# A three-layer block on one core: logits in another PSUM bank, attention's preparation spread over more steps, the copy of the values on ScalarE

## The chip, the core and the metric

The kernel runs on one core of a Trainium2 chip. The metric is device time in microseconds (us), the median of several runs. Its engines are TensorE (PE, with weight loads shown apart as PEld), VectorE (DVE), ScalarE (ACT), GpSimd (POOL) and SyncE (SP, which here only issues DMAs).

## What is computed

The input x is 16 sequences of 512 tokens with 128 features. Three layers follow each other, each on a layer-normalised copy of x:

```python
x = x + 0.5 * ffn(layernorm(x))     # experts, first layer
x = x + attention(layernorm(x))     # 16 heads of 8, causal, ALiBi
x = x + 0.5 * ffn(layernorm(x))     # experts, second layer, same weights
```

`ffn` routes each token to 2 of 8 experts (each a 128 x 128 matrix): logits by a matmul, the two largest, a softmax over them, and a place of the token in its expert's queue (a running count over the sequence); tokens beyond the capacity of 193 are dropped. The kernel computes all eight experts for every token and multiplies the products by gates, which are zero where an expert was not picked or its queue was full.

## The kernel before

x stays in SBUF from start to end. The five engines run their own programs and meet at semaphores only.

**An expert step** (`expert_layer`, `step` of each part, lines 158 to 645) does sequence b and prepares the next two. PE: `turn_h(b+1)` transposes the normalised sequence into one bank (`hT_ps`, line 277); the first of four pairs of expert products (`experts_lo` line 303 into one of four banks, `experts_hi` line 310 into one of two); `logits(b+1)` (line 286); the other three pairs; `places(b+1)` (lines 293 and 295). Logits and places lie in two halves of one bank, `route_ps`, so `logits(b+1)` waits until DVE has read the places of b, which is the last routing instruction of b (the gates, line 553). DVE adds experts 0 to 3 to x (line 561, 16 instructions a step); between these it does the statistics of b+2 (lines 476, 483, 490, 495) and nine pieces of routing for b+1 (`route`, line 503), at positions fixed by `ROUTE_AFTER`: the copy of the logits (line 509) early in the step, the picks (line 532) in its middle, the gates at its end. ScalarE normalises b+2 (line 352), copies the transposes (line 360), takes an exponential for the gates (line 364) and scales experts 4 to 7 (line 374); POOL sums those (lines 426, 433, 440) and takes the root for the layer norm (line 419).

**The first layer's program** is a hardware loop with two steps in its body up to step `EARLY_FROM`, and written out step by step from there. In the written-out steps the first attention sequences are prepared: `EARLY` (line 664) lists for a step and one of three positions in it which pieces run there: statistics, normalisation, transposes, the projections to q and k, and their splits into bf16 parts, the k splits of sequence 0 on DVE, the q splits on POOL. Those that use the PSUM bank 7 (`side_ps`, the same bank as the first layer's `hT_ps`) go through `EARLY_SIDE`. `AttentionGuard.side` makes PE wait before them until that bank's transposes have been copied.

**An attention step** (`attention`, `walk`, line 850) does one sequence in four groups of four heads. PE computes scores twice: by query for the maxima (`take_max_scores`, lines 964 and 967, a ring of three banks, read by DVE's reductions, line 1198) and by key for the exponentials (line 987, another ring of three, read by ScalarE, line 1077); POOL masks the diagonal blocks (line 1158); PE weighs the values (line 1004). `SIDE_WORK` places the projections and the output between them, one after the other in bank 7. `project_v` (line 1023, third group, after its fifth unit) computes the values of the next sequence, and DVE copies them to SBUF (line 1233).

**The end** of attention overlaps the second layer's first step; the second layer is again a loop of two steps, with its last three steps written out. Loops are named by their lines: 1381 (first layer), 1390 (attention), 1404 (second layer).

## Time and profile before

| | |
|---|---|
| three runs | 838.26, 829.43, 835.84 us (median 835.84) |
| profiled execution, device time | 830.55 us |
| its span | 828.8 us |
| first expert layer, about | 0 to 166 us |
| attention, about | 166 to 680 us |
| second expert layer, about | 680 to 829 us |
| busy | PE 94%, DVE 90%, ACT 76%, POOL 65% |
| mean granted PE clock | 0.986 |

In a row of the timeline the idle time before an instruction and what ended it stand in brackets; a busy PE is not a PE at its peak, since matmuls overlap. A group row gives the busy time, the mean of one instruction, and the idle time before.

### The profile page before, as it was taken

How to read it: one execution, taken by the hardware profiler on the slowest of the kernel's cores; microseconds unless marked ns; L12 is line 12 of the kernel's file. 1: busy time of each engine (PE TensorE's matmuls, PEld its weight loads, DVE VectorE, ACT ScalarE, POOL GpSimd, SP SyncE). 2: the span in 40 equal slices, each digit the busy share in tenths (PEclk: the TensorE clock that was granted, in tenths of full speed). 3: DMA queues.
4: the chain of work that ended last, by engine and by line, in shares of the span. 5: the costliest groups of instructions: out<-in, count | busy, mean ns of one | idle time of the engine just before them, and what ended most of it. 6: DMA issues, size and time to landing. Idle time of an engine off the chain costs nothing.

```text
span 828.8 us, 23658 instructions
## 1 busy us (share of the span) xinstructions
PE 780.3 (94%) x6498; PEld 380.8 (46%) x6498; DVE 746.7 (90%) x2543; ACT 629.5 (76%) x1529; POOL 539.0 (65%) x838
## 2 busy tenths in 40 slices
PE   3999999989999999999999999999999998999997
PEld 2545544434444444454454454444444444445443
DVE  4899989989999999999999999999999848999996
ACT  2777777626888888888888888888878766677775
POOL 3787877865567566567567567467453336878887
PEclk9999999977999999999999999999999999999999
DMA  6700000332333233233233233233231000010011
GB/s 172 133 0 0 0 1 20 112 133 93 107 118 105 90 118 106 86 115 108 83 115 111 81 115 115 77 115 117 80 120 36 2 1 15 26 38 25 25 38 39
DMA packets 54969, 62.02 MB, mean 75 GB/s; under 512 B 5696, under 2 KB 48576, under 8 KB 54784
## 3 DMA queue, kind: packets, MB, share of 16 engines
q1 hardware_dynamic: 54912, 61.33, 23.2%
q8 instruction: 27, 0.44, 0.2%
q14 instruction: 30, 0.25, 0.1%
HBM read 31.70 MB, written 29.36 MB: 74 GB/s over the span
## 4 chain that ended last, share of the span: by engine, by line
PE 53%; DVE 16%; issue 7%; POOL 3%; ACT 2%; DVEq 1%; POOLq 0%; ACTq 0%
PE bank L1004 17%; PE bank L964 11%; DVE att_neg_max L1198 8%; PE bank L987 6%; PE bank L1019 4%; PE bank L1043 2%; PE bank L1023 2%; DVE x L561 2%; PE bank L303 2%; PE bank L310 2%; PE bank L967 2%; POOL moe_rstd L419 1%; DVE x L1241 1%; PE bank L1034 1%; PE bank L1017 1%
## 5 line engine op out<-in xcount | busy, mean ns | idle before, releaser
L1198 DVE TENSOR_REDUCE att_neg_max<-bank 128x1 bf16<-128x512 f32 (+3 forms) x704 | 407.9, 637 | 23.7 <-PE bank L967 20.2
L1077 ACT ACTIVATE att_probs<-bank 128x512 f32<-128x512 f32 x640 | 346.8, 596 | 64.1 <-PE bank L987 62.9
L1158 POOL TENSOR_SCALAR_AFFINE_SELECT att_probs<-att_probs 128x512 f32<-128x512 f32 x256 | 159.3, 634 | 201.1 <-ACT att_probs L1077 200.8
L987 PE MATMUL bank<-att_q_st,att_k_st 53*128 53x512 bf16 (+3 forms) x1024 | 210.6, 302 | 1.1 <-ACT att_probs L1077 1.1
L374 ACT ACTIVATE moe_scaled<-bank,moe_gates 128x128 f32<-128x128 f32 x512 | 145.2, 370 | 62.8 <-PE bank L310 57.0
L964 PE MATMUL bank<-att_k_st,att_q_st 51*128 51x384 bf16 (+2 forms) x768 | 180.3, 280 | 6.1 <-DVE att_neg_max L1198 4.6
L1004 PE MATMUL bank<-att_probs,att_v 128*32 128x512 f32 (+3 forms) x2048 | 177.3, 441 | 1.0 <-POOL att_probs L1158 0.4
L561 DVE SCALAR_TENSOR_TENSOR x<-bank,moe_gates,x 128x128 f32 (+1 forms) x512 | 160.4, 339 | 16.6 <-PE bank L303 15.7
L967 PE MATMUL bank<-att_k_st,att_q_st 64*128 64x128 bf16 x1024 | 159.3, 220 | 0.1
L964 PEld LDWEIGHTS bank<-att_k_st,att_q_st 51*128 51x128 bf16 x768 | 70.9, 95 | 177.5 <-DVE att_neg_max L1198 123.9
L303 PE MATMUL bank<-moe_we,moe_hT 128*128 128x512 f32 x256 | 134.2, 606 | 0.8 <-DVE x L1241 0.8
L310 PE MATMUL bank<-moe_we,moe_hT 128*128 128x512 f32 x256 | 131.8, 596 | 0.5 <-ACT moe_scaled L374 0.5
L426 POOL TENSOR_TENSOR moe_part<-moe_scaled 128x256 f32<-128x256 f32 x128 | 94.0, 734 | 42.6 <-ACT moe_scaled L374 39.6
L967 PEld LDWEIGHTS bank<-att_k_st,att_q_st 64*128 64x128 bf16 x1024 | 85.9, 96 | 0.6 <-DVE att_neg_max L1198 0.4
L310 PEld LDWEIGHTS bank<-moe_we,moe_hT 128*128 128x128 f32 x256 | 48.8, 191 | 62.4 <-issue 57.1
L987 PEld LDWEIGHTS bank<-att_q_st,att_k_st 53*128 53x128 bf16 x1024 | 68.6, 94 | 8.7 <-ACT att_probs L1077 5.4
L1004 PEld LDWEIGHTS bank<-att_probs,att_v 128*32 128x32 f32 x2048 | 47.5, 108 | 46.6 <-issue 25.9
L440 POOL TENSOR_TENSOR x<-x,moe_part 128x128 f32 (+1 forms) x128 | 59.5, 465 | 13.0 <-DVE x L561 12.9
L303 PEld LDWEIGHTS bank<-moe_we,moe_hT 128*128 128x128 f32 x256 | 43.9, 192 | 31.6 <-issue 22.5
L433 POOL TENSOR_TENSOR moe_part<-moe_part 128x128 f32<-128x128 f32 x128 | 58.0, 453 | 0.2
L352 ACT ACTIVATE moe_hn<-x,moe_nmr,moe_rstd 128x128 f32 (+1 forms) x120 | 49.4, 494 | 8.8 <-DVE moe_nmr L495 8.8
L419 POOL TENSOR_TENSOR moe_rstd<-moe_veps,f_consts 128x4 f32<-128x4 f32 x32 | 32.5, 1016 | 21.0 <-DVE moe_veps L490 20.0
(83 smaller groups left out, 859.0 us busy)
## 6 DMA issues: line engine op xcount, KB each, us to landing
qk_parts<-att_parts SPq DMA_DIRECT2D x32, 384.0 KB, 2.5
att_q_st<-qk_parts SPq DMA_DIRECT2D x64, 192.0 KB
att_k_st<-qk_parts SPq DMA_DIRECT2D x64, 192.0 KB
qk_parts<-att_parts SPq DMA_DIRECT2D x32, 256.0 KB, 2.1
x<-in_L_attn_x SPq DMA_DIRECT2D x16, 256.0 KB, 2.8
qk_parts<-att_parts SPq DMA_DIRECT2D x32, 128.0 KB, 1.7
out<-x SPq DMA_DIRECT2D x16, 256.0 KB, 2.3
moe_we<-in_L_ffn_We SPq DMA_DIRECT2D x1, 512.0 KB, 4.9
```

Source lines behind the costliest of these rows:

```text
L303: nc.tensor.matmul(lo_ps[t][:], hT[par][:, t * P:(t + 1) * P], we[:, 0:HE, :], start=True, stop=True).then_inc(lo_out, 1)
L310: nc.tensor.matmul(hi_ps[t % 2][:], hT[par][:, t * P:(t + 1) * P], we[:, HE:E, :], start=True, stop=True).then_inc(hi_out, 1)
L374: ins = nc.scalar.activation(scaled[t % 2][:, e, :], hi_ps[t % 2][:, e, :], ACT.Copy, scale=gates[par][:, t, HE + e:HE + e + 1])
L426: nc.gpsimd.tensor_tensor(part2[t % 2][:], scaled[t % 2][:, 0:2, :], scaled[t % 2][:, 2:4, :], ALU.add).then_inc(part_step, 1)
L561: nc.vector.scalar_tensor_tensor(out=xt(b, t), in0=lo_ps[t][:, e, :], scalar=gates[par][:, t, e:e + 1], in1=xt(b, t), op0=ALU.mult, op1=AL ...
L964: nc.tensor.matmul(max_ps[m % RING][:, at:at + width - P], q_st[par][low:low + FAR_ROW, r, i * P:(i + 1) * P], k_st[par][low:low + FAR_ROW ...
L967: mm = nc.tensor.matmul(max_ps[m % RING][:, at + width - P:at + width], q_st[par][low:low + SIDE, r, i * P:(i + 1) * P], k_st[par][low:low ...
L987: mm = nc.tensor.matmul(exp_ps[m % RING][:, c:c + S - j * P], k_st[par][low:low + FINE_ROW, r, j * P:(j + 1) * P], q_st[par][low:low + FIN ...
L1004: mm = nc.tensor.matmul(pv_ps[VW * hh:VW * (hh + 1), j * P:S], v[par][:, j, 4 * half_at + hh, ab, :], probs[g % 2][:, n, c:c + S - j * P], ...
L1077: nc.scalar.activation(probs[g % 2][:, n, :], exp_ps[m % RING][:], ACT.Exp).then_inc(exp_done, 1)
L1158: nc.gpsimd.affine_select(out=view, in_=view, compare_op=ALU.is_ge, fill=0.0, base=0, pattern=[[0, 4], [1, P]], channel_multiplier=-1).the ...
L1198: nc.vector.tensor_reduce(neg_max[par][:, g // 2, g % 2, heads[0]:heads[0] + len(heads), i], max_ps[m % RING][:, 0:len(heads) * width].rea ...
```

## The change

Five edits:

- **Banks.** The logits go into the first 32 columns of the transposes' bank; the places have `banks[ROUTE]` alone. `logits` loses its wait for the gates. `turn_h(b+1)`, which overwrites the logits of b, gets a wait for DVE's copy of them. Places, gates and `ROUTE_AFTER` stay as they are.
- **Side work in the first layer.** As the attention's pieces use that bank too, `AttentionGuard.side` gets a second wait: for DVE's copy of the logits of the running step.
- **Schedule.** `EARLY_FROM` goes from 9 to 5, so the loop of the first layer has two iterations in place of four and eleven steps are written out. The pieces are spread over steps 5 to 15: the four normalisations of a sequence, which ran as one piece, are four pieces in different positions; `turn_h1` goes from step 15 to step 13.
- **Bias.** PE's wait for `bias_ready` moves from right behind the bias matmul to the first use of the bank after it.
- **Values.** `project_v`'s result is copied by ScalarE, with the waits that DVE's copy had.

The diff, cut to its core; behind the bias hunk stand ScalarE's side work (VectorE's loses the same copy), then the first layer's guard and the attention's.

```diff
-    route_ps = banks[guard.ROUTE][:, 0:2 * T * E].rearrange("p (a t e) -> p a t e", a=2, e=E)
+    logits_ps = hT_ps[:, 0:T * E].rearrange("p (t e) -> p t e", e=E)
+    places_ps = banks[guard.ROUTE][:, 0:T * E].rearrange("p (t e) -> p t e", e=E)
...
         def turn_h(b, par):
             if after(b, 0):
                 pe.wait_ge(hT_copied, b)
+                pe.wait_ge(route_step, (b - 1) * RT + 1)
...
         def logits(b, par):
             pe.wait_ge(hT_copied, b + 1)
-            if after(b, 0):
-                pe.wait_ge(route_step, b * RT)
...
-EARLY_FROM = 9
-EARLY = {(9, 1): ["statistics0"], (9, 2): ["aggregate0"], (9, 3): ["add_eps0", "take_root0"],
-         (10, 1): ["shift_mean0"], (10, 2): ["normalise0"], (10, 3): ["spread"],
-         (11, 1): ["bias", "turn_h0"], (11, 3): ["project_q"],
-         (12, 1): ["project_k"], (12, 2): ["split_q0", "split_k0"], (12, 3): ["split_q1", "split_k1"],
-         (13, 1): ["split_q2", "split_k2"], (13, 2): ["statistics1"], (13, 3): ["split_q3", "split_k3"],
-         (14, 1): ["aggregate1"], (14, 2): ["add_eps1", "take_root1"], (14, 3): ["shift_mean1"],
-         (15, 1): ["normalise1", "add_bias"], (15, 3): ["turn_h1"]}
+EARLY_FROM = 5
+EARLY = {(5, 1): ["spread"], (5, 3): ["bias"], (6, 1): ["statistics0"], (6, 3): ["aggregate0"],
+         (7, 1): ["add_eps0", "take_root0"], (7, 3): ["shift_mean0"],
+         (8, 1): ["normalise0_0"], (8, 2): ["normalise0_1"], (8, 3): ["normalise0_2"], (9, 1): ["normalise0_3"],
+         (9, 2): ["turn_h0"], (9, 3): ["statistics1"], (10, 1): ["aggregate1"], (10, 2): ["project_q"],
+         (10, 3): ["split_q0", "add_eps1", "take_root1"], (11, 1): ["shift_mean1"], (11, 2): ["project_k"],
+         (11, 3): ["split_q1", "split_k0"], (12, 1): ["normalise1_0"], (12, 2): ["normalise1_1", "split_k1"],
+         (12, 3): ["normalise1_2", "split_q2"], (13, 1): ["normalise1_3", "split_k2"], (13, 2): ["turn_h1", "split_q3"],
+         (14, 1): ["split_k3"], (15, 2): ["add_bias"]}
...
                     nc.tensor.matmul(side_ps[:, 0:D], bv_cols[:], w["wo"][:], start=True,
                                      stop=True).then_inc(bias_out, 1)
-                    pe.wait_ge(bias_ready, 1)
                 elif what in EARLY_SIDE:
                     guard.side(step)
+                    if what == "turn_h0":
+                        pe.wait_ge(bias_ready, 1)
...
+            if what == "project_v":
+                if after(b, 0):
+                    act.wait_ge(pv_out, b * GROUPS)
+                nc.scalar.activation(
+                    v[1 - par][:].rearrange("p t r s c -> p t r (s c)").rearrange(
+                        "p t r (k c) -> p t r k c", c=VS)[:, :, :, 0:4:3, 0:HD],
+                    side_ps[:].rearrange("p (t r s c) -> p t r s c", t=T, s=2, c=HD), ACT.Copy).then_inc(side_read, 1)
...
     def turn_h(self, b):
+        if isinstance(b, int) and b == EARLY_FROM + 2:
+            self.nc.tensor.wait_ge(self.att.sems["bias_ready"], 1)
...
     def side(self, step):
         self.nc.tensor.wait_ge(self.moe1["hT_copied"], min(step + 2, NSEQ))
+        self.nc.tensor.wait_ge(self.moe1["route_step"], min(step + 1, NSEQ - 1) * 12 + 1)
```

## Rows read from the trace of the kernel before

**Rows 1.** The page's first part: busy time and share of PE.
```profile
PE 780.3 (94%) x6498; PEld 380.8 (46%) x6498; DVE 746.7 (90%) x2543; ACT 629.5 (76%) x1529; POOL 539.0 (65%) x838
```

**Rows 2.** Windows: length, busy of PE, PEld, DVE, ACT, POOL, granted clock, DMA.
```profile
46.48:64.32 17.84, 17.39 (x66) 8.81 (x64) 16.91 (x100) 13.25 (x46) 14.50 (x27) 1.00 0.00 0
...
180.00:192.00 12.00, 11.53 (x66) 5.08 (x64) 11.51 (x23) 4.43 (x10) 0.00 (x0) 0.50 0.35 115
...
420.35:451.26 30.91, 30.27 (x343) 14.58 (x343) 29.13 (x61) 26.26 (x53) 19.11 (x27) 1.00 0.30 103
```

**Rows 3.** Timeline of DVE, two loop steps: start, length, line, tiles, [idle before].
```profile
82.14 0.17 DVE L553 SCALAR_TENSOR_TENSOR moe_gates<-bank,moe_gw 128x32 f32<-128x32 f32 x1
...
91.32 0.18 DVE L553 SCALAR_TENSOR_TENSOR moe_gates<-bank,moe_gw 128x32 f32<-128x32 f32 x1
...
94.00 0.18 DVE L509 COPY moe_L<-bank 128x32 f32<-128x32 f32 x1
...
94.34 0.68 DVE L495 SCALAR_TENSOR_TENSOR moe_nmr<-moe_mean_var,moe_rstd 128x4 f32<-128x4 f32 x1 [0.17 <-POOL moe_rstd L419]
...
99.95 0.17 DVE L553 SCALAR_TENSOR_TENSOR moe_gates<-bank,moe_gw 128x32 f32<-128x32 f32 x1
```

**Rows 4.** Timelines of PE and PEld in those steps: places, then the logits' weights.
```profile
88.94 0.19 PE L293 MATMUL bank<-moe_picks,bf_consts 128*128 128x32 bf16 x1 [0.21 <-DVE moe_picks L532]
...
91.55 0.97 PEld L286 LDWEIGHTS bank<-moe_wrT,moe_hT 128*128 128x128 f32 x8 [0.90 <-DVE moe_gates L553]
```

**Rows 5.** Timeline of DVE, three unrolled steps of the second layer: gates.
```profile
800.48 0.17 DVE L553 SCALAR_TENSOR_TENSOR moe_gates<-bank,moe_gw 128x32 f32<-128x32 f32 x1
...
809.09 0.17 DVE L553 SCALAR_TENSOR_TENSOR moe_gates<-bank,moe_gw 128x32 f32<-128x32 f32 x1
...
817.18 0.17 DVE L553 SCALAR_TENSOR_TENSOR moe_gates<-bank,moe_gw 128x32 f32<-128x32 f32 x1
```

**Rows 6.** Timeline of DVE, steps 10 to 14 of the first layer.
```profile
116.52 0.17 DVE L536 TENSOR_SCALAR moe_den<-moe_egap 128x4 f32<-128x4 f32 x1 [0.73 <-ACT moe_egap L364]
...
122.82 0.35 DVE L561 SCALAR_TENSOR_TENSOR x<-bank,moe_gates,x 128x128 f32<-128x128 f32 x1 [1.61 <-PE bank L303]
...
133.12 0.35 DVE L561 SCALAR_TENSOR_TENSOR x<-bank,moe_gates,x 128x128 f32<-128x128 f32 x1 [1.37 <-PE bank L303]
...
160.32 0.17 DVE L553 SCALAR_TENSOR_TENSOR moe_gates<-bank,moe_gw 128x32 f32<-128x32 f32 x1
```

**Rows 7.** Groups of DVE's instructions, 99.98 to 160.32 us: the preparation's.
```profile
L1210 DVE BATCH_NORM_STATS2 att_bn<-x 128x6 f32<-128x128 f32 x8 | 1.7, 272 | 0.0
...
L1263 DVE COPY att_bv_cols<-att_bv_col 128x128 f32<-128x128 f32 x1 | 0.2, 221 | 0.0
```

**Rows 8.** Timeline of PE, end of the first layer.
```profile
163.42 0.63 PE L1017 MATMUL bank<-f_consts,att_hn 128*128 128x128 f32 x4
...
167.77 1.13 PE L1019 MATMUL bank<-att_hT,att_wk 128*128 128x512 f32 x2 [0.78 <-ACT att_qk L1101]
...
168.83 0.33 PE L964 MATMUL bank<-att_k_st,att_q_st 51*128 51x384 bf16 x1
```

**Rows 9.** Timeline of DVE, third quarter of an attention step.
```profile
423.18 0.69 DVE L1233 COPY att_v<-bank 128x512 f32<-128x512 f32 x1 [0.24 <-PE bank L1023]
...
423.79 2.08 DVE L1198 TENSOR_REDUCE att_neg_max<-bank 128x1 bf16<-128x384 f32 x4
```

**Rows 10.** Timeline of PE, the same stretch.
```profile
423.28 0.22 PE L967 MATMUL bank<-att_k_st,att_q_st 64*128 64x128 bf16 x1
...
424.43 0.22 PE L967 MATMUL bank<-att_k_st,att_q_st 64*128 64x128 bf16 x1
...
428.65 0.23 PE L1029 MATMUL bank<-bf_consts,att_neg_max 128*32 128x128 bf16 x1 [0.53 <-DVE x L1241]
```

**Rows 11.** Timeline of ScalarE, the same stretch.
```profile
423.42 1.08 ACT L1077 ACTIVATE att_probs<-bank 128x512 f32<-128x512 f32 x2 [0.52 <-PE bank L987]
...
424.75 1.08 ACT L1077 ACTIVATE att_probs<-bank 128x512 f32<-128x512 f32 x2 [0.24 <-PE bank L987]
```

More of the change, by code:

```diff
@@ L282, in logits @@
             pe.wait_ge(hT_copied, b + 1)
-            if after(b, 0):
-                pe.wait_ge(route_step, b * RT)
             for t in range(T):
-                mm = nc.tensor.matmul(route_ps[:, 0, t, :], hT[par][:, t * P:(t + 1) * P], wrT[:],
+                mm = nc.tensor.matmul(logits_ps[:, t, :], hT[par][:, t * P:(t + 1) * P], wrT[:],
                                       start=True, stop=True)
@@ L292, in places @@
             pe.wait_ge(route_step, b * RT + PICKED)
-            nc.tensor.matmul(route_ps[:, 1, :, :], consts.before_b, picks[:], start=True, stop=False)
+            nc.tensor.matmul(places_ps[:], consts.before_b, picks[:], start=True, stop=False)
             for s in range(1, T):
-                mm = nc.tensor.matmul(route_ps[:, 1, s:T, :], consts.ones_b, picks[:, 0:T - s, :],
+                mm = nc.tensor.matmul(places_ps[:, s:T, :], consts.ones_b, picks[:, 0:T - s, :],
                                       start=False, stop=(s == T - 1))
@@ L508, in route @@
                 dve.wait_ge(logits_out, b + 1)
-                nc.vector.tensor_copy(L[:], route_ps[:, 0]).then_inc(route_step, 1)
+                nc.vector.tensor_copy(L[:], logits_ps[:]).then_inc(route_step, 1)
             elif n == 1:
@@ L552, in route @@
                     dve.wait_ge(scaled_done, (b - 1) * T)
-                nc.vector.scalar_tensor_tensor(out=gates[par][:], in0=route_ps[:, 1], scalar=float(CAP),
+                nc.vector.scalar_tensor_tensor(out=gates[par][:], in0=places_ps[:], scalar=float(CAP),
                                                in1=gw[:], op0=ALU.is_lt, op1=ALU.mult).then_inc(
@@ L1090, in side @@
         def side(b, par, half, what):
-            if what in ("project_v", "output", "turn_o0", "turn_o1"):
+            if what in ("output", "turn_o0", "turn_o1"):
                 return
             act.wait_ge(turned, use(b, what))
+            if what == "project_v":
[5 more added lines that the diff above has]
+                    side_ps[:].rearrange("p (t r s c) -> p t r s c", t=T, s=2, c=HD), ACT.Copy).then_inc(side_read, 1)
             if what == "turn_h":
@@ L1133, in early @@
                     act.wait_ge(ops.weights_in, ops.N_WEIGHTS)
+                    act.wait_ge(ops.v_set, ops.N_V)
                     nc.scalar.activation(bq_scaled[:], bq_col[:], ACT.Copy, scale=HD ** -0.5).then_inc(bias_scaled, 1)
                     act.wait_ge(bias_scaled, 1)
-                elif what[:-1] == "normalise":
-                    for t in range(T):
-                        normalise(int(what[-1]), int(what[-1]), 0, f"normalise{t}")
+                elif what[:-3] == "normalise":
+                    normalise(int(what[-3]), int(what[-3]), 0, "normalise" + what[-1])
                 elif what in EARLY_SIDE:
@@ L1228, in side @@
         def side(b, par, half, what):
-            if what == "project_v":
-                dve.wait_ge(turned, use(b, what))
-                if after(b, 0):
-                    dve.wait_ge(pv_out, b * GROUPS)
-                nc.vector.tensor_copy(
-                    v[1 - par][:].rearrange("p t r s c -> p t r (s c)").rearrange(
-                        "p t r (k c) -> p t r k c", c=VS)[:, :, :, 0:4:3, 0:HD],
-                    side_ps[:].rearrange("p (t r s c) -> p t r s c", t=T, s=2, c=HD)).then_inc(side_read, 1)
-            elif what == "output":
+            if what == "output":
                 dve.wait_ge(turned, use(b, what))
@@ L1277, in attention @@
     return Stage(sync_part(), tensor_part(), scalar_part(), gpsimd_part(), vector_part(),
-                 {"side_read": side_read, "max_read": max_read, "exp_done": exp_done, "pv_read": pv_read,
+                 {"side_read": side_read, "bias_ready": bias_ready, "max_read": max_read, "exp_done": exp_done, "pv_read": pv_read,
                   "use": use, "NM": NM, "NE": NE, "HALVES": HALVES})
```

## The prediction

> **What bounds the kernel now.** I read the page first, then the windows, and then the timelines engine by engine. The page gives PE 94% [rows 1], which is an average over stages with different limits, so each stage is read by itself.
>
> In an expert step DVE and PE are both near full: of a loop iteration of 17.84 us (two steps) DVE is busy 16.91 and PE 17.39 [rows 2]. Which one sets the pace is seen in who waits. PE waits for DVE twice a step, at the places for the picks (0.21 us) and at the logits for the gates (the weight loads stand 0.90 us) [rows 4]. DVE waits for the root from POOL, 0.17 us, and for nothing of PE's [rows 3]. So DVE, with POOL's root in its loop, sets the pace, and PE's waits show slack.
>
> The hardware loop costs something too. Two loop steps take 99.95 - 82.14 = 17.81 us from gates to gates [rows 3]; in the written-out steps of the second layer one takes 809.09 - 800.48 = 8.61, and the last but one, which has no statistics, 817.18 - 809.09 = 8.09 [rows 5]. An iteration thus pays 17.81 - 2 x 8.61 = 0.59 us for going round.
>
> Where attention is prepared, steps 9 to 14 take 160.32 - 99.95 = 60.37 us from gates to gates [rows 3, 6]. Written out and with nothing added they would take 5 x 8.61 + 8.09 = 51.1. The preparation costs 9.2 us. Of that DVE's own pieces are at most 6.8: ten groups, the first 1.7 and the last 0.2 [rows 7]. The rest are waits: 0.73 behind ScalarE, where four normalisations in a row delay the exponential, 1.61 and 1.37 for products that PE starts late because side work and the wait for the bias stand ahead of them [rows 6]. These three are 3.7 us; 1.3 of them cost nothing, as the step's usual small waits are gone then.
>
> In an attention step PE is busy 30.27 of 30.91 us, DVE 29.13, ScalarE 26.26 [rows 2]. Here PE is the bound, and it waits visibly in one place, 0.53 us before the transposes of line 1029, behind DVE's addition of the output [rows 10].
>
> **The change, part by part.** *Logits' bank.* In each step the wait for the gates goes. It stands on PE, which is not the pace. What is late next is DVE's picks: PE gets to the places sooner and waits there longer. The step can fall only by what DVE idles; I take 0. Bounds: DVE idles 0.93 in two steps [rows 2], and with all of it gone in some 14 pairs that is 13 us of gain. A loss would need `turn_h`'s new wait to bind; DVE copies the logits at 94.00 [rows 3], and the transposes that overwrite them stand behind the next places, a step after 88.94 [rows 4], so 0 there.
>
> *Loop.* Two iterations of the first loop become four written-out steps: 2 x 0.59 = 1.2 us gained; between 0, if written-out code costs as much, and 1.2.
>
> *Preparation.* The same DVE pieces run, 6.8 us. They now lie in nine steps instead of five, and each of these has DVE's 0.17 wait [rows 3], which an added piece can fill: 6.8 - 9 x 0.17 = 5.3. The three waits go: the normalisations come one at a time, PE no longer stands still behind the bias, and side work lies ahead of the third pair of products and not the second, which DVE needs later. New is PE's wait for the copy of the logits. That copy ends 94.00 + 0.18 = 94.18 in a plain step, 5.2 us after the places' start at 88.94; PE has behind the places four transposes, three pairs' worth of products less one and the logits, about as much. So PE stands some tenths in front of each of the four later pieces, and up to 1.1 us of projection follow (length in rows 8). Nothing of this is in DVE's way, since the third pair is read late in the step; but it pushes the last products, the scaling and with it POOL's root. I put 1.2 us on all of it. Excess afterwards 5.3 + 1.2 = 6.5, so 9.2 - 6.5 = 2.7 gained. Bounds: all side work hidden, 9.2 - 5.3 = 3.9 gained; or all of PE's side work in the path, with two projections of 1.1 and two sets of transposes of 0.6 [rows 8], so 6.8 + 3.4 = 10.2 and 1.0 lost. The value lies nearer the first, as PE's waits in rows 4 are slack.
>
> *End of the layer.* From the last gates (160.32) to the first scores of attention (168.83) 8.5 us pass [rows 6, 8]. The transposes that start at 163.42 and delay the last pair to 163.88 go out of it: 0.46. The second projection waits 0.78 for ScalarE's copy of the first [rows 8]; ScalarE no longer normalises four tiles in this step, so it comes sooner. Together between 0.46 and 1.24; I take 1.0. The q and k splits end later in the layer than now, but their transfers still have several us before the first scores.
>
> *Values.* DVE loses a copy of 0.69 us, 16 times. At most that is 11.0 us. But the copy lies in a hole: PE spends that time on the values, and no new scores come. Four reductions follow at 423.79 and take 2.08, the last of them about 0.68, so the others stand 0.46 apart [rows 9]. The third needs scores whose last matmul starts at 424.43 and takes 0.22, so 424.65 and a semaphore [rows 10]. It starts now at 423.79 + 2 x 0.46 = 424.71. Without the copy the first two go sooner (the second's scores start at 423.28) and the third finds the same scores at the same time. What comes behind it, with the 0.53 wait at 428.65, stays. Gain 0.
>
> ScalarE takes 0.54 for such a tile (two in 1.08) [rows 11]. Its copy can start when DVE's does, at 423.18 [rows 9], and then pushes the exponential at 423.42 to 423.74, by 0.32. The idle 0.24 before 424.75 [rows 11] takes most of that back; what stays is 0.08, or 1.3 us in 16 steps, on an engine that has 4.6 us to spare in a step. I count 0.5 lost. Bounds: 0, and the whole 16 x 0.54 = 8.6.
>
> *Clock.* At the start of attention the granted clock is 0.50 (1.2 GHz), as from 180 to 192, after scores that come at DVE's pace; DVE is still busy 11.51 of those 12 us [rows 2]. So the low clock costs little, and I leave it as it is: 0. The Trainium skill (TensorE: Matmul & The Clock Gate, HAM oscillation — how this bites in real kernels) says that a PE left idle between bursts falls back to the low clock. By that, less work for PE at the layer's end would bring the fall sooner; the sum by the trace is 0, by the rule a loss, the last rival.
>
> **Sum.** 1.2 + 2.7 + 1.0 - 0.5 = 4.4 us. From the profiled execution (830.55) that gives 826.1, from the median of the runs (835.84) 831.4. The profiled one lies near the fastest of the runs (829.43), so I take the mean of these four executions, 833.5, as the level, and forecast 829.
>
> **The rivals.**
>
> - *The copy is in attention's path.* If the reductions behind it do start when scores are there, 0.39 sooner, and PE follows, 16 x 0.39 = 6.2 come on top: 823. For it: PE's one wait is behind DVE. Against it: the third reduction is bound by PE.
> - *ScalarE becomes the pace of attention,* the side of slower. Its place is the copy between two exponentials; if nothing of it is absorbed it costs 0.54 each, 8.6 instead of 0.5: 837. It makes the kernel slower from (4.4 + 0.5) / 16 = 0.31 a copy on. For it: the push is 0.32 at first. Against it: the idle time right behind.
> - *The waits only move.* PE's new waits for the logits' copy cost what the old ones did, the preparation keeps its 9.2: 829 + 2.7 = 832.
> - *PE's wait at the logits was in the loop after all,* and DVE's 0.17 goes in some 28 steps: 4.8 more, 824. Against it: DVE's idle time ends on POOL.
> - *The low clock lasts longer.* In a steady step PE has 0.64 us to spare [rows 2], so four us of it at half speed cost nearly four: 833.
>
> **How the numbers follow.** Forecast 0.42; copy in the path 0.13; ScalarE the pace 0.10; waits move 0.22; logits in the loop 0.06; clock 0.07. The range goes from below the first rival to above the second, 819 to 838, which also takes in the runs' scatter. One per cent, about what a measurement of this kernel can tell from no change, is 8.3 us. The copy in the path (10.6) and the logits in the loop (9.2) are beyond it: 0.2 with the forecast's tail. Slower by over 1% needs ScalarE's full price and a bad preparation besides: 0.07. The rest, 0.73, is within 1%.
>
> **What would show it.** Right: written-out steps of 8.6 us from step 5 on, gates of step 15 some 4 us sooner, no wait over 1 us of DVE for products in steps 9 to 13, steady attention steps of 30.9 us with DVE idle at the values instead of copying, second layer's steps unchanged. Wrong: attention steps of 30.5 or less (the copy was in the path) or 31.2 and more with PE waiting on exponentials (ScalarE is), loop steps of the second layer below 8.6 and 9.1, or written-out steps with idle time that ends on nothing.

## The result and the profile after

The changed kernel takes 830.03 us in the median of 20 runs (826.28 to 835.51), the kernel before 835.77 in 20 runs beside it (829.43 to 841.99): ratio 0.9949, 95% interval 0.9930 to 0.9967, so 2.8 to 5.8 us less. The profiled execution took 826.28 us with a span of 824.5; before it was 830.55 and 828.8. The prediction was 829 us, within 1% of before.

In the trace of after the lines have moved: the reductions of the scores from L1198 to L1207, their matmuls from L964 and L967 to L965 and L968, the exponentials from L1077 to L1079, the projections from L1019 to L1020. The page's first part and its group for the reductions, which answers to the waits behind the values (before: idle 23.7, of it 20.2 for PE):

```profile
PE 777.2 (94%) x6498; PEld 382.2 (46%) x6498; DVE 738.6 (90%) x2527; ACT 638.0 (77%) x1545; POOL 538.6 (65%) x838
...
L1207 DVE TENSOR_REDUCE att_neg_max<-bank 128x1 bf16<-128x512 f32 (+3 forms) x704 | 409.3, 637 | 35.7 <-PE bank L968 32.2
```

DVE lost 8.1 us of busy time, ScalarE got 8.5 more. The values' copies are 16 x 0.69 = 11.0 us of DVE, and the reductions' idle time grew by 35.7 - 23.7 = 12.0. What was copying is now waiting for scores. That DVE lost 8.1 and not 11.0 is in the main one short instruction, the addition of line 542: its 32 take 10.7 us instead of 8.0, and e1 and e2 tell why.

The windows of after that answer to [rows 2] (two loop steps of the first layer, the start of attention, a steady attention step), and two loop steps of the second layer, one by one:

```profile
45.19:63.19 18.00, 17.74 (x66) 9.01 (x65) 16.97 (x99) 13.63 (x47) 14.47 (x26) 1.00 0.00 0
170.00:182.00 12.00, 11.70 (x56) 5.42 (x55) 10.63 (x22) 2.51 (x6) 5.03 (x6) 0.50 0.46 151
414.76:445.66 30.90, 30.29 (x345) 14.58 (x342) 28.64 (x60) 26.76 (x54) 19.14 (x27) 1.00 0.31 103
...
733.57:742.33 8.76, 8.34 (x33) 4.23 (x32) 8.50 (x50) 6.24 (x23) 7.20 (x13) 1.00 0.10 30
742.33:751.51 9.18, 8.97 (x34) 4.59 (x33) 8.51 (x51) 6.93 (x25) 7.25 (x13) 1.00 0.10 29
```

The same two steps of the second layer in the kernel before, in the same view:

```profile
738.80:747.40 8.60, 8.38 (x33) 4.41 (x32) 8.43 (x50) 6.16 (x22) 7.18 (x13) 1.00 0.10 30
747.40:756.49 9.09, 8.98 (x34) 4.37 (x32) 8.47 (x51) 6.95 (x25) 7.34 (x14) 1.00 0.10 29
```

The attention step is what it was, 30.90 us. But the loop steps, which the prediction left alone, grew: 17.69 to 17.94 in the second layer, 17.84 to 18.00 in the first.

DVE's timeline of after, which answers to [rows 3, 5, 6, 9]: gates, DVE's longer waits in the preparation, and a reduction in attention:

```profile
63.19 0.17 DVE L553 SCALAR_TENSOR_TENSOR moe_gates<-bank,moe_gw 128x32 f32<-128x32 f32 x1
...
100.10 0.17 DVE L553 SCALAR_TENSOR_TENSOR moe_gates<-bank,moe_gw 128x32 f32<-128x32 f32 x1
...
120.93 0.35 DVE L561 SCALAR_TENSOR_TENSOR x<-bank,moe_gates,x 128x128 f32<-128x128 f32 x1 [0.47 <-PE bank L303]
...
122.29 0.68 DVE L495 SCALAR_TENSOR_TENSOR moe_nmr<-moe_mean_var,moe_rstd 128x4 f32<-128x4 f32 x1 [0.91 <-POOL moe_rstd L419]
...
131.90 0.68 DVE L495 SCALAR_TENSOR_TENSOR moe_nmr<-moe_mean_var,moe_rstd 128x4 f32<-128x4 f32 x1 [0.94 <-POOL moe_rstd L419]
...
155.80 0.17 DVE L553 SCALAR_TENSOR_TENSOR moe_gates<-bank,moe_gw 128x32 f32<-128x32 f32 x1
...
417.86 1.02 DVE L1207 TENSOR_REDUCE att_neg_max<-bank 128x1 bf16<-128x384 f32 x2 [0.42 <-PE bank L968]
```

From the gates of step 9 to those of step 15 it is 155.80 - 100.10 = 55.7 us, before 60.4 [rows 3, 6]. The waits of 1.61, 1.37 and 0.73 are gone; a shorter one for products and two for the root from POOL have come.

PE's timeline of after, which answers to [rows 4, 8, 10]: its wait for the bias, three of the four later pieces of side work with idle time ahead of them, the first projections and scores of attention, and places and transposes at a loop step's end:

```profile
71.05 0.66 PE L279 MATMUL bank<-f_consts,moe_hn 128*128 128x128 f32 x4 [1.24 <-DVE att_out_bias L1267]
...
103.07 0.63 PE L1018 MATMUL bank<-f_consts,att_hn 128*128 128x128 f32 x4 [0.31 <-issue]
112.31 1.10 PE L1020 MATMUL bank<-att_hT,att_wq 128*128 128x512 f32 x2 [0.28 <-issue]
...
141.41 0.63 PE L1018 MATMUL bank<-f_consts,att_hn 128*128 128x128 f32 x4 [0.66 <-issue]
...
162.67 1.13 PE L1020 MATMUL bank<-att_hT,att_wk 128*128 128x512 f32 x2 [0.95 <-ACT att_qk L1110]
163.73 0.33 PE L965 MATMUL bank<-att_k_st,att_q_st 51*128 51x384 bf16 x1
...
423.13 0.23 PE L1030 MATMUL bank<-bf_consts,att_neg_max 128*32 128x128 bf16 x1 [0.50 <-DVE x L1242]
...
739.90 0.22 PE L295 MATMUL bank<-moe_picks,bf_consts 128*128 128x24 bf16 x3
740.54 0.65 PE L279 MATMUL bank<-f_consts,moe_hn 128*128 128x128 f32 x4 [0.42 <-DVE moe_g L537]
```

Laid side by side, the two profiled executions divide like this (DVE's gates, first scores, span):

| stretch | before, us | after, us | difference |
|---|---|---|---|
| to the first gates | 16.97 | 16.41 | -0.56 |
| gates of steps 0 to 5 | 47.32 | 46.78 | -0.54 |
| gates 5 to 15 (written out or with preparation) | 96.03 | 92.61 | -3.42 |
| gates 15 to the first scores | 8.51 | 7.93 | -0.58 |
| first scores to the second layer's first gates | 504.58 | 504.13 | -0.45 |
| second layer, gates 0 to 14 | 135.68 | 136.92 | +1.24 |
| to the end | 19.74 | 19.74 | 0 |
| span | 828.8 | 824.5 | -4.3 |

The first two lines are chance in the main: the kernel before and run e4 have the same code there, and their gates 0 to 2 took 20.85 and 23.15 us in their profiles. So the change is worth -3.42 - 0.58 + 1.24 and some tenths, and the experiments look at these three.

One more number serves all comparisons. Each run lists its span and its mean granted clock; 2 x (1 - clock) x span is the time that it spent at 1.2 GHz, 23 to 50 us of a run. Over the 253 runs listed, a straight line with a level of its own for each kernel gives 0.39 us of time per us at 1.2 GHz. Most of the scatter between executions of one kernel is that. "Level" below is a kernel's time at 35 us of low clock, less that of the kernel before from the same chip, with a standard error of 0.4. The runs of before that stand beside the changed kernel's list no clock, so its own level, -4.0, is taken against the mean of the kernel before on the three chips of the experiments.

### The profile page after: what moved, and what is told of

Read it like the earlier page. It is cut to its first block, busy times and chain, and to the rows that moved or that the text cites. A ratio compares the mean times of both kernels' runs of the same rounds, so it can differ in the third digit from the quotient of the medians.

```text
span 824.5 us, 23350 instructions
## 1 busy us (share of the span) xinstructions
PE 777.2 (94%) x6498; PEld 382.2 (46%) x6498; DVE 738.6 (90%) x2527; ACT 638.0 (77%) x1545; POOL 538.6 (65%) x838
## 4 chain that ended last, share of the span: by engine, by line
PE 62%; DVE 13%; issue 5%; POOL 2%; ACT 1%; DVEq 1%; POOLq 0%; ACTq 0%
PE bank L1005 18%; PE bank L965 12%; PE bank L988 7%; DVE att_neg_max L1207 6%; PE bank L303 5%; PE bank L310 4%; PE bank L1020 4%; PE bank L1044 2%; PE bank L1024 2%; PE bank L968 2%; DVE x L561 2%; PE bank L1018 1%; DVE x L1242 1%; PE bank L1035 1%; PE bank L286 1%
## 5 line engine op out<-in xcount | busy, mean ns | idle before, releaser
L1207 DVE TENSOR_REDUCE att_neg_max<-bank 128x1 bf16<-128x512 f32 (+3 forms) x704 | 409.3, 637 | 35.7 <-PE bank L968 32.2
L1079 ACT ACTIVATE att_probs<-bank 128x512 f32<-128x512 f32 x640 | 346.7, 596 | 53.6 <-PE bank L988 50.9
L965 PE MATMUL bank<-att_k_st,att_q_st 51*128 51x384 bf16 (+2 forms) x768 | 180.6, 281 | 5.1 <-DVE att_neg_max L1207 3.7
L968 PE MATMUL bank<-att_k_st,att_q_st 64*128 64x128 bf16 x1024 | 159.8, 221 | 0.0
L965 PEld LDWEIGHTS bank<-att_k_st,att_q_st 51*128 51x128 bf16 x768 | 71.1, 95 | 176.7 <-DVE att_neg_max L1207 129.4
L968 PEld LDWEIGHTS bank<-att_k_st,att_q_st 64*128 64x128 bf16 x1024 | 86.2, 96 | 0.5
L419 POOL TENSOR_TENSOR moe_rstd<-moe_veps,f_consts 128x4 f32<-128x4 f32 x32 | 32.5, 1017 | 20.5 <-DVE moe_veps L490 19.3
```

The lines of the kernel that those rows point to most:

```text
L965: nc.tensor.matmul(max_ps[m % RING][:, at:at + width - P], q_st[par][low:low + FAR_ROW, r, i * P:(i + 1) * P], k_st[par][low:low + FAR_ROW ...
L968: mm = nc.tensor.matmul(max_ps[m % RING][:, at + width - P:at + width], q_st[par][low:low + SIDE, r, i * P:(i + 1) * P], k_st[par][low:low ...
L1079: nc.scalar.activation(probs[g % 2][:, n, :], exp_ps[m % RING][:], ACT.Exp).then_inc(exp_done, 1)
L1207: nc.vector.tensor_reduce(neg_max[par][:, g // 2, g % 2, heads[0]:heads[0] + len(heads), i], max_ps[m % RING][:, 0:len(heads) * width].rea ...
```

## Experiments

**e1 and e2: what lengthened the loop steps.** e1 puts the old wait back, e2 undoes the logits' part as a whole.

```diff
 e1 and e2: logits
             pe.wait_ge(hT_copied, b + 1)
+            if after(b, 0):
+                pe.wait_ge(route_step, b * RT)
 e2 alone: transposes, bank, side work
-                pe.wait_ge(route_step, (b - 1) * RT + 1)
...
+    logits_ps, places_ps = route_ps[:, 0], route_ps[:, 1]
...
-        self.nc.tensor.wait_ge(self.moe1["route_step"], min(step + 1, NSEQ - 1) * 12 + 1)
```

> The changed kernel with one line put back: TensorE waits for the gates before the logits again; the bank, the places and all else stay as changed. In the second layer an iteration of the loop went from 17.69 us to 17.94 with the change, which the prediction had as unchanged. Theory A (logits that come earlier move VectorE's short operations against GpSimd's, and VectorE, the pace, meets them less well): iterations of 17.69 +- 0.05, so 6 x 0.25 = 1.5 us off the second layer, and together with the first layer's steps a time 1 to 2 us below the changed kernel. Theory B (the new bank or turn_h's new wait for the logits' copy costs it): the iteration stays at 17.94 and the time within 0.5 us of the changed kernel. Theory C (nothing of the logits: code placement): the same as B here.

> The changed kernel without the logits' part: logits and places share one bank again, the wait for the gates is back, turn_h's and the side work's new waits for the logits' copy are gone; preparation, unrolling and the values on ScalarE stay as changed. Theory A and theory B: iterations of the second layer at 17.69 +- 0.05, time 1 to 2 us below the changed kernel. Theory C (code placement): 17.94 stays. For the preparation: if the side work's new wait costs the tenths that the prediction put on it, steps 9 to 14 (55.70 us with the change) take 1 us less; if it is slack, the same.

e1: 834.30 us, ratio 0.9993 (0.9964 to 1.0023), level -0.3. e2: 831.37 us, ratio 0.9951 (0.9924 to 0.9978), level -3.1. No theory had e1: with the wait back the second step of an iteration is neither 8.60 nor 8.76 but 8.98. In e2 it is 8.60 again, so the logits' part is the cause of that step. Six iterations at 0.38 are 2.3 of the 2.8 us between the two levels. The other step, the one across the loop's edge (from one iteration to the next), stays at 9.19 in e2 (before 9.09; e4 9.09, e3 9.11); those 0.09 are not the logits'. In DVE's timelines of e2 and of the changed kernel they are a second idle time of 0.08 us in that step, ended by nothing that the profile shows, which before, e3 and e4 don't have; where it comes from was not settled.

Two more expectations of e2 failed. It was to be 1 to 2 us below the changed kernel, and its level is 0.9 above (standard error 0.5). And steps 9 to 14, which were to take 1 us less than 55.70 or the same, take 56.67. So the logits' part costs time in the loops and gains it where attention is prepared: gates 5 to 15 take 93.19 us in e2 and 92.61 with the change. On the whole it gains a little.

Why 8.60, 8.76 and 8.98 is seen in DVE's and POOL's timelines. First the end of the step in the run with the old bank, e2, with PE's places and transposes:

```profile
745.57 0.22 PE L296 MATMUL bank<-moe_picks,bf_consts 128*128 128x24 bf16 x3
745.94 0.65 PE L278 MATMUL bank<-f_consts,moe_hn 128*128 128x128 f32 x4 [0.16 <-issue]
...
746.25 0.77 POOL L427 TENSOR_TENSOR moe_part<-moe_scaled 128x256 f32<-128x256 f32 x1 [0.57 <-ACT moe_scaled L375]
...
746.27 0.16 DVE L543 TENSOR_TENSOR moe_g<-moe_g,moe_first 128x32 f32<-128x32 f32 x1
...
746.61 0.46 DVE L546 TENSOR_TENSOR moe_gw<-moe_g,moe_w 128x32 f32<-128x32 f32 x1
```

The changed kernel, here with an instruction from early in the step:

```profile
735.05 0.45 POOL L433 TENSOR_TENSOR moe_part<-moe_part 128x128 f32<-128x128 f32 x1
...
735.22 0.32 DVE L490 TENSOR_SCALAR moe_veps<-moe_mean_var 128x4 f32<-128x4 f32 x1
...
740.44 0.73 POOL L426 TENSOR_TENSOR moe_part<-moe_scaled 128x256 f32<-128x256 f32 x1 [0.27 <-ACT moe_scaled L374]
...
740.76 0.45 DVE L542 TENSOR_TENSOR moe_g<-moe_g,moe_first 128x32 f32<-128x32 f32 x1
...
741.40 0.23 DVE L545 TENSOR_TENSOR moe_gw<-moe_g,moe_w 128x32 f32<-128x32 f32 x1
```

And e1:

```profile
749.20 0.73 POOL L428 TENSOR_TENSOR moe_part<-moe_scaled 128x256 f32<-128x256 f32 x1 [0.47 <-ACT moe_scaled L376]
...
749.32 0.65 DVE L544 TENSOR_TENSOR moe_g<-moe_g,moe_first 128x32 f32<-128x32 f32 x1
```

What differs is the length of a few short DVE instructions. The addition of line 542 has both operands in SBUF. Where it starts 0.02 after POOL's addition it takes 0.16. Where it starts 0.32 or 0.12 after it, it lasts until POOL's has ended (741.17 and 749.93) and some 0.05 beyond. The product of line 545, of the same make, then pays in e2, where the addition went through: 0.46 against 0.23. Line 490, early in the step, ends some 0.03 behind POOL's addition of line 433 where that is still running. With these and the product of line 537 taken off, the rest of a step within an iteration is the same in every run to 0.07 us (the same iteration in each, lines of the changed kernel, us):

| run | step | 490 | 537 | 542 | 545 | rest |
|---|---|---|---|---|---|---|
| before | 8.60 | 0.19 | 0.18 | 0.16 | 0.46 | 7.61 |
| e2 | 8.61 | 0.21 | 0.18 | 0.16 | 0.46 | 7.60 |
| e5 (below) | 8.65 | 0.20 | 0.18 | 0.45 | 0.23 | 7.59 |
| after | 8.76 | 0.32 | 0.18 | 0.45 | 0.23 | 7.58 |
| e1 | 8.98 | 0.32 | 0.18 | 0.65 | 0.23 | 7.59 |
| e11 (below) | 8.87 | 0.15 | 0.72 | 0.16 | 0.31 | 7.54 |
| before, across the edge | 9.09 | 0.16 | 0.18 | 0.37 | 0.23 | 8.15 |
| after, across the edge | 9.18 | 0.16 | 0.18 | 0.37 | 0.23 | 8.24 |

Nor is it only this step. In the fourteen traces, of the operations of lines 537, 542 and 545 that start during POOL's addition of line 426 with at least 0.25 us of it left, all 137 that start up to 0.05 us after it take 0.18 or less, and all 339 that start later end 0.05 behind it. A shift of a tenth of a microsecond between the engines (0.02 in e2, 0.12 in e1) thus goes with a step that is 0.37 longer, and it does so in each turn of the loop. The Trainium skill (SBUF — State Buffer, 🔬 SBUF: two separate sides) says that a VectorE operation with two inputs in SBUF and a GpSimd operation that reads SBUF take one port pair in turns, the loser blocked for the whole instruction; the trace agrees for the two later starts, with 0.45 and 0.65 in place of 0.16. In e2 POOL's addition starts first by the profile and still doesn't block the other; it takes 0.77 itself instead of 0.73.

**e5: the transposes' new wait alone.** TensorE has run the places of the step before, which waited for a later value of the same semaphore, so this wait is always fulfilled when TensorE comes to it.

```diff
-                pe.wait_ge(route_step, (b - 1) * RT + 1)
```

> The changed kernel without the new wait of the expert layers' transposes for the logits' copy. It says nothing that TensorE doesn't know: the places, which TensorE ran before, waited for a later step of the same semaphore. Theory D (a wait costs even where it is fulfilled: TensorE has nothing queued behind the places, so each further wait there, with its value worked out in a register, delays the transposes): from the last places to the first transpose of a loop step 0.32 us as in the run with the old bank, not 0.53 to 0.58; the step within an iteration of the second layer 8.60, not 8.76; the iteration 17.80 +- 0.05; 1 to 2 us off the whole. Theory B' (logits in the transposes' bank cost by themselves): the gap shrinks or not, the step stays at 8.76. The step across the loop's edge stays at 9.18 in both.

830.06 us, ratio 0.9943 (0.9915 to 0.9971), level -4.0. The step within an iteration went from 8.76 to 8.65, as theory D had it in direction; the gap from places to transposes only from 0.64 (start to start, above) to 0.53, where e2 has 0.37. So the fulfilled wait delays PE by 0.11 us there, and by 0.09 in the step across the edge, which yet takes 9.18 as before; in the written-out steps it delays nothing that can be seen. It reaches the step by way of POOL. Without it POOL's addition of line 433 starts 0.27 ahead of line 490 and not 0.17, and line 490 waits less for its end, 0.20 in place of 0.32:

```profile
742.67 0.45 POOL L432 TENSOR_TENSOR moe_part<-moe_part 128x128 f32<-128x128 f32 x1
...
742.94 0.20 DVE L489 TENSOR_SCALAR moe_veps<-moe_mean_var 128x4 f32<-128x4 f32 x1
```

The rest of PE's gap stays unexplained, and the whole time shows no difference.

**e3 and e4: the values.** e3 is the changed kernel with the copy on DVE, e4 the kernel before with the copy on ScalarE.

```diff
 e4 (e3 is its reverse): ScalarE's side work
+            if what == "project_v":
...
+                nc.scalar.activation(v[1 - par]..., side_ps..., ACT.Copy).then_inc(side_read, 1)
 VectorE's side work
-            if what == "project_v":
...
-                nc.vector.tensor_copy(v[1 - par]..., side_ps...).then_inc(side_read, 1)
```

> The changed kernel with the copy of the values back on VectorE. My theory (the copy lies in a hole of VectorE, ScalarE absorbs it): steady attention steps stay at 30.90 +- 0.05 us, VectorE's idle time at the largest reductions goes back from 35.7 to about 24 us, the time stays within 1 us of the changed kernel. Rival (the copy was in the path): steps 0.39 longer, +6 us. Rival (ScalarE pays for it): steps shorter, up to -8 us.

> The kernel before with this one edit, the copy of the values on ScalarE. My theory: steady steps of 30.90 us and a time within 1 us of before (0 to +0.5). Rival (copy in the path): -6 us. Rival (ScalarE the pace): up to +8 us.

e3: 829.48 us, ratio 0.9945 (0.9917 to 0.9973); e4: 835.92, ratio 1.0004 (0.9979 to 1.0028). Levels -2.9 and +0.3. Steady attention steps take 30.88 to 30.91 us with the copy on either engine, in both kernels (e3's level is 1.1 us above the changed kernel's, some two standard errors, which none of its steps shows). The pages' groups of the reductions, e3 and then e4:

```profile
L1200 DVE TENSOR_REDUCE att_neg_max<-bank 128x1 bf16<-128x512 f32 (+3 forms) x704 | 408.0, 637 | 23.5 <-PE bank L968 20.3
```

```profile
L1205 DVE TENSOR_REDUCE att_neg_max<-bank 128x1 bf16<-128x512 f32 (+3 forms) x704 | 409.2, 637 | 36.0 <-PE bank L967 32.5
```

The 12 us move between copying and waiting and never reach the step. Both rivals fall. ScalarE's timeline of the changed kernel, which answers to [rows 11], shows the room that it had, 0.19 us of idle time ahead of its copy and 0.60 a little later:

```profile
417.59 0.60 ACT L1099 ACTIVATE att_v<-bank 128x512 f32<-128x512 f32 x1 [0.19 <-PE bank L1024]
...
424.77 1.70 ACT L1079 ACTIVATE att_probs<-bank 128x512 f32<-128x512 f32 x3 [0.60 <-PE bank L988]
```

**e6: written-out steps alone,** on the kernel before.

```diff
-EARLY_FROM = 9
+EARLY_FROM = 5
```

> The kernel before with only the loop of the first layer cut to two iterations (steps 5 to 8 written out, preparation left where it was). My theory: gates to gates of steps 5 to 8 become 8.6 us each, two of them 0.57 to 0.6 us shorter than across the loop's edge, so 1.2 us in all, and every later step unchanged: a time 1.2 us below before. Rival (written-out code costs as much, for its instructions have to be fetched): 0.

835.80 us, ratio 0.9997 (0.9967 to 1.0026), level +0.6. Gates 5 to 9 took 35.02 us against 35.66: 0.64 gained, half of what was expected, and the steps are 8.96 and 8.55 in turn, not 8.61 each. In the whole time it can't be seen.

The table above tells why it is half. With the four operations taken off, these four steps fell by 1.3 us, from 31.9 to 30.6: the loop's edge is there, and about as dear as expected. In the kernel before DVE stands at it for 0.37 to 0.42 us in the first layer that nothing in the profile ends, 0.27 in the second, and waits longer for POOL's root there, 0.34 us against 0.17 and 0.12 within an iteration. A row of the second layer:

```profile
747.85 0.87 DVE L476 BATCH_NORM_STATS2 moe_bn<-x 128x6 f32 x4 [0.27 <-issue]
```

But the four operations grew from 3.8 to 4.4 us. In the two steps of 8.96 line 542 takes 0.45 and 0.69, where before it took 0.37 twice, and line 490 0.28 and 0.30 instead of 0.16.

**e7 and e9: the preparation's waits.** e9 puts back the wait for the bias, e7 that and the normalisations four in a row.

```diff
 e7 and e9: TensorE, behind the bias' product
+                    pe.wait_ge(bias_ready, 1)
 e7 alone
-         (8, 1): ["normalise0_0"], (8, 2): ["normalise0_1"], (8, 3): ["normalise0_2"], (9, 1): ["normalise0_3"],
+         (8, 2): ["normalise0_0", "normalise0_1", "normalise0_2", "normalise0_3"],
...
+         (11, 3): ["split_q1", "split_k0"], (12, 2): ["normalise1_0", "normalise1_1", "normalise1_2", "normalise1_3", "split_k1"],
...
```

> The changed kernel with two of the preparation's old waits put back: TensorE waits for the bias right behind its product, and the four normalisations of a sequence run in a row, ahead of the exponential of a step. My theory (these waits are what the spread preparation saved): the step with the first row of normalisations and the one with the second are 0.4 to 0.7 us longer each, the one behind the bias 0.3 to 1.0; gates of the last step 1.1 to 2.2 us later than in the changed kernel. Rival (the spread of VectorE's pieces and later positions did it, the waits were covered): gates of the last step within 0.4 us.

> The changed kernel with only TensorE's wait for the bias put back behind its product; the normalisations stay one at a time. The run with both waits back took 3 us more than the changed kernel at the same time at half clock, and its profile had step 5 and 6 at 11.8 and 11.3 us (9.1 and 9.9 with the change) beside 6.8 us at half clock. Theory E (the wait for the bias is the larger part, and TensorE's pause at it brings the clock down behind it): steps 5 and 6 together 2 us or more longer than in the changed kernel, the clock at half after step 5 again, the whole 1.5 to 2.5 us above the changed kernel. Rival (the fall of the clock there was chance, the rows of normalisations carry the loss): steps 5 and 6 within 0.6 us of the changed kernel's, no fall of the clock, the whole within 1 us.

e7: 834.04 us, ratio 0.9982 (0.9956 to 1.0009), level -0.7. e9: 832.49, ratio 0.9994 (0.9968 to 1.0020), level -2.6. So most of the gain is gone in e7, and 1.4 us of it in e9. The windows of e9 around the wait, and PE's wait itself:

```profile
68.80:72.20 3.40, 0.38 (x3) 0.19 (x1) 3.37 (x23) 2.32 (x9) 2.62 (x6) 0.97 0.01 2
72.20:75.60 3.40, 3.38 (x4) 1.32 (x5) 1.23 (x5) 0.00 (x0) 0.55 (x2) 0.53 0.00 0
```

```profile
72.22 2.07 PE L303 MATMUL bank<-moe_we,moe_hT 128*128 128x512 f32 x2 [3.04 <-DVE att_out_bias L1268]
```

PE stands 3.04 us for an addition of 0.28 us, because DVE reaches it late in its step; in the next 3.4 us the clock is at 0.53, and DVE, out of products, is busy 1.23. Gates 5 to 7 take 22.47 us, with the change 19.04, so theory E holds there; the whole, expected 1.5 to 2.5 us above the changed kernel, is 1.4 above it by the levels. The rows of normalisations cost 0.9 us more in e7 (gates 8 to 15: 65.13, with the change 64.23), about 0.45 each, the 0.4 to 0.7 that was expected, of which 0.4 is won back up to the first scores. By the levels e7 is 1.9 above e9 (standard error 0.6), which its steps don't show in full. The clock was at half behind this wait in e7's profile too, for 6.8 us. In the kernel before, where the wait stands in step 11, PE's pause is shorter, 1.19 us (0.89 in e4), yet the same fall stands behind it in the profiles of e4 and e6. So e9 prices the wait at its new place, and what its removal saved against the kernel before is not measured by it.

```profile
123.34 0.66 PE L1017 MATMUL bank<-f_consts,att_hn 128*128 128x128 f32 x4 [1.19 <-DVE att_out_bias L1266]
```

```profile
123.00:124.00 1.00, 0.66 (x5) 0.66 (x6) 0.28 (x2) 0.00 (x0) 1.00 (x2) 1.00 0.00 0
124.00:126.00 2.00, 2.00 (x4) 0.73 (x4) 0.78 (x6) 0.60 (x1) 1.47 (x3) 0.60 0.00 0
```

These rows are e6's. The profile of before itself shows no fall there, and the kernels with the change have pauses of 1.2 to 1.5 us in this part without one. Why it falls behind some pauses and not behind others was not settled.

**e8: the second transposes back in the last step.**

```diff
-         (12, 3): ["normalise1_2", "split_q2"], (13, 1): ["normalise1_3", "split_k2"], (13, 2): ["turn_h1", "split_q3"],
-         (14, 1): ["split_k3"], (15, 2): ["add_bias"]}
+         (12, 3): ["normalise1_2", "split_q2"], (13, 1): ["normalise1_3", "split_k2"], (13, 2): ["split_q3"],
+         (14, 1): ["split_k3"], (15, 2): ["add_bias"], (15, 3): ["turn_h1"]}
```

> The changed kernel with the second sequence's transposes of the preparation back in the last step. My theory (end of the layer): they stand again in front of the last pairs of products, 0.46 us, and the projections that follow start later; first scores of attention 0.5 to 1.0 us later than in the changed kernel measured from the last gates. Rival (the end is set by VectorE's additions of the last products, the transposes beside them are covered): within 0.2 us.

829.99 us, ratio 0.9940 (0.9918 to 0.9962), level -4.0. PE's timeline of e8 at the layer's end, and its last gates:

```profile
159.32 0.60 PE L1018 MATMUL bank<-f_consts,att_hn 128*128 128x128 f32 x4
...
163.45 1.13 PE L1020 MATMUL bank<-att_hT,att_wk 128*128 128x512 f32 x2 [0.95 <-ACT att_qk L1110]
164.51 0.33 PE L965 MATMUL bank<-att_k_st,att_q_st 51*128 51x384 bf16 x1
```

```profile
156.68 0.17 DVE L553 SCALAR_TENSOR_TENSOR moe_gates<-bank,moe_gw 128x32 f32<-128x32 f32 x1
```

The transposes stand in front of the last two pairs of products again, and the scores come 164.51 - 156.68 = 7.83 us behind the gates; with the change it is 7.93. The rival holds, the transposes are covered; from the gates of step 13 to the scores e8 is even 0.35 us shorter. What brought the 0.58 is told by e1 and e2, which have the transposes early and the old wait: 8.49 and 8.50, as before. e1 differs from the changed kernel by this wait alone, so the wait is the cause. That PE's slack hides its price in the steps, and that it comes due at the end of the layer, where PE has only its own work left, is an explanation that no run tests further.

**e10 to e12: on from the change.** e10 joins e5 and e8, e11 writes out the second layer's loop besides, e12 the first layer's too.

```diff
 e11
-            with eng.Fori(0, NSEQ // 2 - 2) as i:
-                two.step(2 * i + 1, 1, i + 1, True, True, True)
-                two.step(2 * i + 2, 0, i + 2, True, True, True)
+            for b in range(1, NSEQ - 3):
+                two.step(b, b % 2, (b + 2) // 2, True, True, True)
```

> The changed kernel without the transposes' new wait and with the second sequence's transposes back in the last step. From the two runs that had one of these each: steps within an iteration 8.65 instead of 8.76 (7 of them, 0.8 us), 0.35 us from step 13 to the first scores; together 1.1 us below the changed kernel at the same time at half clock. Rival (each was made up for elsewhere): within 0.3 us of it.

> The kernel of the run before it with the second layer's loop written out as well. Theory (the loop's edge costs what the steps across it take longer): 12 steps of 8.75 us as the written-out ones of the first layer (8.96 and 8.55 in turn) instead of 8.65 and 9.18 in turn, 2 us less in all. Rival (written-out code has to be fetched, which gives it back, as the unrolled loop of the first layer alone brought nothing measurable): within 0.5 us, with waits that end on nothing at the steps' begin. By the best case, 8.62 a step, 3.5 us less.

> The same with the first layer's last two iterations written out too. Theory: steps across the edge 9.23 and 9.13 become 8.6 to 8.96, 0.5 to 1.0 us less than the run before it. Rival (fetching the code at the start of the program, beside the loads of x): 0, or some tenths slower.

828.63, 828.55 and 828.91 us; ratios 0.9916 (0.9882 to 0.9949), 0.9917 (0.9891 to 0.9944) and 0.9946 (0.9919 to 0.9974); levels -4.5, -5.2 and -5.8. The levels go down by steps that are hardly more than their errors (e10 by 0.5 where 1.1 were expected, e11 by 0.7 where 2 were, e12 by 0.6 where 0.5 to 1.0 were); no interval lies below that of the changed kernel. Two steps of e11's second layer in the windows, and DVE and POOL in one of them:

```profile
739.28:748.15 8.87, 8.51 (x35) 4.34 (x34) 8.61 (x50) 6.67 (x22) 7.26 (x14) 1.00 0.11 30
748.15:757.03 8.88, 8.51 (x34) 4.33 (x34) 8.62 (x50) 6.66 (x22) 7.27 (x14) 1.00 0.11 30
```

```profile
745.76 0.73 POOL L425 TENSOR_TENSOR moe_part<-moe_scaled 128x256 f32<-128x256 f32 x1
...
745.83 0.72 DVE L536 TENSOR_TENSOR moe_g<-moe_second,moe_egap 128x32 f32<-128x32 f32 x1
```

A written-out step takes 8.87 us each time, two of them 17.75, where the loop of e10 has 8.65 + 9.18 = 17.83. There is no edge any more: by the table's rest two steps are 15.1 us instead of 15.8. But now another of DVE's small operations, the product of line 537 (0.18 us elsewhere), starts 0.07 behind POOL's in each step and stands for 0.72, and what the edge gave back is gone again.

## Why the prediction was right, and where it wasn't

The sum was 4.4 us, the two profiled executions differ by 4.3, and the levels by 4.0. That is nearer than its terms deserve: most were off, and their errors cancel. That is luck. The forecast also took 833.5 as the level of before, 2.3 below the median of the 20 runs.

- **Loop.** 1.2 us were counted and 0.64 came (e6). "An iteration thus pays 17.81 - 2 x 8.61 = 0.59 us for going round" is about right: without the four short operations two iterations lost 1.3 us. What failed is the step from there to the gain, that a written-out step takes the 8.61 of [rows 5] wherever it stands. e6 has 8.96 and 8.55 in turn, since the operations that POOL holds up grew by 0.67 us; in e11 they take back nearly all that the edge gave.
- **Preparation.** Right in size, in part by luck. Gates 5 to 15 lost 3.42 us, less the 0.64 of e6 this is 2.8, predicted 2.7; but 0.6 of it are the logits', since e2, with their old wait, loses 2.84 there. That leaves 2.2. That the bias' wait and the rows of normalisations cost time is borne out by e9 and e7, at their new places; the share of each in the 2.2 is not shown. The new waits of PE for the logits' copy came as said, 0.31, 0.28 and 0.66 ahead of three of the four pieces; in e2, which doesn't have that wait, both sets of transposes start without idle time. Not foreseen were pauses of PE of 1.2 to 1.5 us, for the bias and for the picks, and DVE's two for the root (0.91, 0.94). The 1.2 us of the sum were meant for the root too; what delays it in these steps no run tests.
- **End of the layer.** The term was 1.0, the stretch fell by 0.58, and neither of its causes did it. The transposes cost nothing where they stood (e8), and ScalarE's copy between the projections is waited for longer, 0.95 against 0.78 [rows 8].
- **Logits.** "A loss would need `turn_h`'s new wait to bind ... so 0 there" failed, and so did the 0 of gain. The wait removed was slack in the loops' steps but not at the layer's end (0.56 of the 0.58), nor where attention is prepared (0.6). The wait added never binds and still shifts PE by 0.11, and POOL with it, against DVE. That the "second layer's steps" stay "unchanged" was to be a sign of being right, and it did not come: of the 0.25 us that an iteration there lost, 0.16 are the logits', and 1.24 us were lost in all, the other 0.09 an iteration among them. A priced list of DVE's instructions can't show this: the prediction took their lengths as fixed, while [rows 3] and the like hold operations whose length depends on when POOL starts.
- **Values.** Right, gain 0, for the reason given: behind the copy the scores are late. ScalarE's copy took 0.60 and not 0.54, and all of it was absorbed, so the 0.5 lost were 0.
- **Clock.** The low stretch at the start of attention was 23.9 us instead of 20.5, and from the first scores on nothing was lost, as said. The difference isn't the change's: e4 and e6, with the old preparation, have 23.9 too, and e5 and e9, with the new one, 20.5. But low clock elsewhere is the main part of what makes executions of one kernel differ by up to 12 us, which the prediction called scatter.

Of the rivals, the copy in the path and ScalarE as the pace are refuted by e3 and e4, the low clock by the stretch of attention. "The waits only move" holds for the places of the waits and not for the sum. The logits' wait did matter, but not as that rival had it: its removal cost time in the loops' steps and gained it elsewhere.

## What to carry to other kernels

A step that alternates between two lengths is to be taken apart before its long half is called the loop's edge: idle time at the edge goes when the loop is written out, but instructions whose length hangs on another engine fall anew, and here they took back half of it or more. A wait with slack in every step can still be owed at the end of a stage, and a wait that never holds can still delay its engine, so read both in the loop and where the stage ends. Where two engines run at near the same pace, look for instructions whose length varies in the trace before: they tell that a shift of a tenth of a microsecond may be worth more than the work that was moved.

## What the runs showed of the hardware

- A DVE addition or product of two SBUF operands (0.16 to 0.18 us where nothing holds it up) that starts 0.07 us or more after a POOL addition ends some 0.05 after it (0.45 and 0.65 us for line 542, 0.72 for line 537); started 0.02 after it, it takes 0.16 and POOL's is 0.77 instead of 0.73.
- A semaphore wait that is already fulfilled delayed PE by 0.09 to 0.11 us in the steps of a loop (e5), and by nothing that can be seen in written-out steps.
- At a loop's edge DVE stands for 0.24 to 0.42 us that nothing in the profile ends; written out in e11, the steps don't have this idle time (e6 has 0.28 us of it in one of its four written-out steps, elsewhere in the step).
- TensorE's low clock takes 23 to 50 us of a run (worked out from the mean granted clocks), and by the line through the 253 runs each microsecond of it costs 0.39 us. In e1 it came at the end of attention, where PE is busy without a break and DVE little, for 13.7 us:

```profile
669.00:683.00 14.00, 14.00 (x68) 4.63 (x71) 3.76 (x20) 5.49 (x10) 3.43 (x5) 0.51 0.00 1
```

The second layer's first step took 25.68 us there, and 19.57 in the profile of the changed kernel, where the clock stayed at 1.00.
